# Attention values made as columns with their sums by products with ones, and a new order of loads and side work, in a decoder block on one core

## The diff under test

The products with the values now give 32 columns, 16 of values and 16 zeros or the other way round, so that two heads accumulate to one block of columns as the projection wants them; a second set of products with ones gives the sums in the same layout. The copy, the two sets of transposes and the division in rows fall away: a reciprocal and a multiplication of 128 x 224 elements take their place. W2 is loaded behind all the stacks; half of each weight's absolute sum goes from VectorE to ScalarE, that of W2 to slot 4, and the totals from slot 2 to the end of slot 5 (TOTALS = HB + 1). GpSimd's second root (1, 0) now stands behind one chunk, root (1, 1) behind six. The normalization of elements 4 and 5 goes to ScalarE, and the biases of values are spread among the remainders.

```diff
+        V_ORDER = (2, 0, 3, 1, 4, 5, 6, 7)
+        TOTALS = HB + 1
@@ SyncE
             for unit in range(len(UNITS)):
                 for side, j in ((0, 0), (0, 1), (1, 0), (0, 2), (1, 1), (1, 2)):
                     stack(unit, side, j)
-                if unit == 0:
-                    ffn_weights(1)
+            ffn_weights(1)
@@ GpSimd
+            pool.memset(sum_s[:, 0::2, :], 1.0).then_inc(vones_ok, 1)
+            pool.memset(sum_s[:, 1, :], 0.0).then_inc(vones_ok, 1)
+            pool.memset(v_s[:, :, :, 1, :], 0.0).then_inc(vones_ok, 1)
...
-            ternary(0)
+            pool.wait_ge(thr_ok, 2)
+            ternary(0, (0,))
             inverse_root(1, 0)
-            ternary(1)
+            ternary(0, (1, 2, 3))
+            ternary(1, (0, 1))
             inverse_root(1, 1)
+            ternary(1, (2, 3))
@@ ScalarE
+            def weight_sum(i):
+                w, n = (w1_s, w2_s)[i], KD * F // 2
+                act.wait_ge(ld_w[i], 16)
+                act.activation(low_s[:, i, :].bitcast(BF16), w[:].rearrange("p a b -> p (a b)")[:, n:2 * n], ACT.Abs,
+                               accum_out=wsum[:, i, 1:2]).then_inc(wsa_ok, 1)
...
+            weight_sum(0)
+            shift_out(0)
...
-            def values_out(b):
-                act.wait_ge(pv_ok, NG * b + NG)
-                after(act, op_ok, b)
-                act.copy(ov_s[:], banks[OV][:, 0:NG * S].rearrange("p (g s) -> p g s", g=NG)).then_inc(ov_ok, 1)
...
             def a_slot(b):
-                if b >= 2:
-                    values_out(b - 2)
                 if b >= 1:
-                    for g in range(NG):
+                    for g in range(NG - 1):
                         probs(b - 1, g)
                 if b >= 2:
                     heads_out(b - 2)
-                shift_out(b)
+                if b >= 1:
+                    probs(b - 1, NG - 1)
+                    shift_out(b)
+                if b == HB:
+                    weight_sum(1)
@@ VectorE
-            weight_sum(0, 1)
             for b in range(HB, B - 2):
                 add_value_bias(b)
...
             def divide(b):
-                dve.reciprocal(rec_s[:], o[:, :, DH]).then_inc(rec_ok, 1)
-                dve.tensor_tensor(o_s[:].rearrange("p (h d) -> p h d", h=NH), o[:, :, 0:DH],
-                                  rec_s[:].unsqueeze(2).to_broadcast([S, NH, DH]), ALU.mult).then_inc(o_ok, 1)
+                dve.wait_ge(pv_ok, NG * b + NG)
+                after(dve, otl_ok, b)
+                dve.reciprocal(den_s[:], banks[OV][:, KD * S:2 * KD * S]).then_inc(den_ok, 1)
+                dve.wait_ge(den_ok, b + 1)
+                dve.tensor_tensor(banks[SMALL][:, 0:KD * S], banks[OV][:, 0:KD * S], den_s[:], ALU.mult).then_inc(o_ok, 1)
             def a_slot(b):
-                if b >= 3:
-                    residual(b - 3)
+                if b == TOTALS + 1:
+                    weight_totals()
...
-                if b == 1:
-                    weight_sum(1, 0)
...
-                if b == 1:
-                    weight_sum(1, 1)
+                if b == HB:
+                    weight_sum(1, 0)
                 if b >= 2:
-                    heads_low(b - 2)
-                if b == 2:
-                    weight_totals()
+                    residual(b - 2)
@@ TensorE
             def values(b, pair):
...
-                for g in (2 * pair, 2 * pair + 1):
-                    for i in range(GH):
-                        mm = pe.matmul(banks[OV][QUAD * i:QUAD * i + DH + 1, S * g:S * g + S], v_s[:, b, GH * g + i, :],
-                                       pt_s[:, g, i, :], start=True, stop=True)
+                for odd in range(2):
+                    g = 2 * pair + odd
+                    for n, left in ((pair, lambda i: v_s[:, b, GH * pair + i, odd:odd + 2, :]),
+                                    (KD + pair, lambda i: sum_s[:, odd:odd + 2, :])):
+                        for i in range(GH):
+                            mm = pe.matmul(banks[OV][QUAD * i:QUAD * i + QUAD, S * n:S * n + S],
+                                           left(i).rearrange("p c d -> p (c d)"), pt_s[:, g, i, :],
+                                           start=(odd == 0 and n == pair), stop=(odd == 1 and n > pair))
                     mm.then_inc(pv_ok, 1)
-            def values_to_rows(b):
-                for g in range(NG):
-                    mm = pe.transpose(banks[OP][0:S, P * g:P * g + P], ov_s[:, g, :], eye_s[:])
-                mm.then_inc(op_ok, 1)
-            def heads_to_columns(b):
-                for k in range(KD):
-                    mm = pe.transpose(banks[SMALL][:, S * k:S * k + S], o_s[:, P * k:P * k + P], eye_s[0:S, 0:S])
-                mm.then_inc(otp_ok, 1)
             def weight_sums():
-                pe.wait_ge(ws_ok, 4)
+                pe.wait_ge(ws_ok, 2)
+                pe.wait_ge(wsa_ok, 2)
+                pe.wait_ge(x1_ok, TOTALS - 1)
             def a_slot(b):
...
                 scores(b, 3)
                 if b >= 1:
                     scores_t(b - 1, 3)
-                if b >= 2:
-                    heads_to_columns(b - 2)
                 if b >= 1:
                     values(b - 1, 0)
-                if b == 2:
-                    weight_sums()
+                if b >= 2:
+                    project(b - 2)
                 shift_to_columns(b)
                 if b >= 1:
                     values(b - 1, 1)
-                if b >= 2:
-                    project(b - 2)
+                if b == TOTALS:
+                    weight_sums()
```

More of the change, by code:

```diff
@@ L91, in build @@
         bqk_s = sb("bqk_s", [P, 4])
-        bv_s = sb("bv_s", [S, D])
         bout_s = sb("bout_s", [S, D])
@@ L105, in build @@
         x1_s = sb("x1_s", [S, B, D])
+        bv_s = x1_s[:, B - 1, :]
         with ExitStack() as rows:
@@ L120, in build @@
         tmp = sb("tmp", [S, 2, B])
-        v_s = sb("v_s", [S, B, NH, DH + 1])
+        v_s = sb("v_s", [S, B, NH // 2, 3, DH])
+        sum_s = sb("sum_s", [S, 3, DH])
         nmax = sb("nmax", [S, 2, NH])
         pt_s = sb("pt_s", [S, NG, GH, S])
-        ov_s = sb("ov_s", [P, NG, S])
-        rec_s = sb("rec_s", [S, NH])
-        o_s = sb("o_s", [S, D])
         ot_h = sb("ot_h", [P, KD, S], F32R)
@@ L135, in build @@
         p2t_s = sb("p2t_s", [CP, CC, S])
+        with ExitStack() as slots:
+            den_s = sb("den_s", [P, KD * S], F32, slots)
         yt_h = sb("yt_h", [P, KD, S], F32R)
@@ L209, in build @@
         rest_ok = sems("rest_ok0 rest_ok1 rest_ok2 rest_ok3 rest_ok4 rest_ok5 rest_ok6")
-        warm_ok, ones_ok, vones_ok, mask_ok, ovz_ok = sems("warm_ok ones_ok vones_ok mask_ok ovz_ok")
-        eps_ok, away_ok, dev_ok, mid_ok, set_ok, begin_ok, xna_ok = sems(
-            "eps_ok away_ok dev_ok mid_ok set_ok begin_ok xna_ok")
+        warm_ok, ones_ok, vones_ok, mask_ok = sems("warm_ok ones_ok vones_ok mask_ok")
+        eps_ok, away_ok, dev_ok, mid_ok, set_ok, begin_ok, xna_ok, wsa_ok = sems(
+            "eps_ok away_ok dev_ok mid_ok set_ok begin_ok xna_ok wsa_ok")
         st_ok, mv_ok, var_ok, root_ok, proot_ok, xn_ok = sems("st_ok mv_ok var_ok root_ok proot_ok xn_ok")
@@ L221, in build @@
         woh_ok, wol_ok, otl_ok, ytl_ok = sems("woh_ok wol_ok otl_ok ytl_ok")
-        st_p, exp_ok, pv_ok, ov_ok, op_ok, rec_ok, o_ok, otp_ok, ot_ok, ao_ok, x1_ok = sems(
-            "st_p exp_ok pv_ok ov_ok op_ok rec_ok o_ok otp_ok ot_ok ao_ok x1_ok")
+        st_p, exp_ok, pv_ok, den_ok, o_ok, ot_ok, ao_ok, x1_ok = sems("st_p exp_ok pv_ok den_ok o_ok ot_ok ao_ok x1_ok")
         xr_ok, xtp_ok, xt_ok, ttp_ok, tt_ok, s2_ok, sc_ok, nm2_ok, e2_ok, r2_ok = sems(
@@ L261, in build @@
         V_BANK = (4, 5, 2, 3, 4, 5, 7, 5)
-        V_FREE = (0, 0, 0, 0, 1, 2, 0, 6)
-        OV, OP, SMALL, AO = 4, 5, 6, 7
+        V_ORDER = (2, 0, 3, 1, 4, 5, 6, 7)
+        V_FREE = (0, 0, 0, 0, 2, 4, 0, 6)
+        OV, SHIFT, SMALL, AO = 4, 5, 6, 7
         XT, TT, SC, YY, PT, CO = 0, 0, 1, 2, 3, 5
@@ L273, in shift_bank @@
         def shift_bank(b):
-            return banks[OP if b else SMALL][0:NH, 0:S]
+            return banks[SHIFT if b else SMALL][0:NH, 0:S]
         HIDDEN_BANK = [HID[f % 2] for f in range(FB)] + [(*HID, CO)[f % 3] for f in range(FB)]
@@ L360, in _, with ternary @@
         def _(pool):
-            def ternary(i):
-                pool.wait_ge(thr_ok, 2)
+            def ternary(i, chunks):
                 w, t = ((w1_s, w1_r), (w2_s, w2_r))[i]
@@ L366, in ternary @@
                 tf = t[:].rearrange("p a b -> p (a b)")
-                for c in range(KD * F // TC):
+                for c in chunks:
                     n = KD * F // TC * i + c
@@ L413, in _ @@
                 weight_low(c)
-            pool.memset(v_s[:, :, :, DH:DH + 1], 1.0).then_inc(vones_ok, 1)
             weight_low(4)
@@ L422, in _ @@
             pool.wait_ge(ld_c, 16 * 4)
-            pool.wait_ge(xn_ok, B - 2)
-            pool.wait_ge(mid_ok, 2)
```

(151 more changed lines are left out.)

## The program it belongs to

```python
# x: (8, 112, 256); ctx_1024: (8, 375, 256); 16 heads of 16
def attn(x):                        # sparse band mask
    q, k, v = split(x @ w_qkv + b_qkv)
    scores = where(mask, einsum('bhid,bhjd->bhij', q, k) * dh ** -0.5, -inf)
    out = einsum('bhij,bhjd->bhid', softmax(scores), v)
    return out @ w_out + b_out
def xattn(q_in, ctx):               # one head of 256
    y = softmax(masked(q_in @ Wq.T @ (ctx @ Wk.T).T / 16)) @ (ctx @ Wv.T)
    return y
def ternary(w):                     # values -1, 0, 1
    scale = mean(abs(w))
    return clip(round(w / scale), -1, 1)
def ffn(x):
    return gelu(x @ ternary(W1).T + b1) @ ternary(W2).T + b2

x = x + attn(layernorm(x))
x = x + xattn(layernorm(x), ctx_1024)
x = x + ffn(layernorm(x))
```

## Baseline

| stretch of the profiled execution | length us | PE busy | DVE busy | ACT busy | POOL busy |
|---|---|---|---|---|---|
| 7 to 28: first norm, queries, keys, values | 21.00 | 19.79 | 16.41 | 15.77 | 9.73 |
| 34 to 39: slot 1 | 5.00 | 4.90 | 4.65 | 2.75 | 4.85 |
| 55.65 to 61.55: one steady slot | 5.90 | 5.90 | 4.32 | 3.07 | 5.82 |
| 89 to 124: cross attention, start of the feed-forward | 35.00 | 35.00 | 23.55 | 18.35 | 11.54 |
| 132 to 152: end of the feed-forward | 20.00 | 16.92 | 9.89 | 7.57 | 0.74 |

### One profiled run, no edit

One profiled execution on the slowest core, in us unless ns is written; L12 is line 12 of the kernel. 1 busy time (PEld: TensorE's weight loads), 2 busy tenths in 40 slices (PEclk: granted clock), 3 DMA queues, 4 the chain that ended last, 5 costly groups with the idle time before them and its releaser, 6 DMA issues.

```text
span 151.9 us, 3827 instructions
## 1 busy us (share of the span) xinstructions
PE 144.1 (95%) x1427; PEld 123.7 (81%) x1427; DVE 102.9 (68%) x260; ACT 78.0 (51%) x176; POOL 74.3 (49%) x111
## 2 busy tenths in 40 slices
PE   6989989869999999999999999999999999999893
PEld 2458959758988989989877988988889988989792
DVE  0569985799857768769746675767577478649721
ACT  0687588615546455454637334443447977159200
POOL 3307462799210899997999967115510133010000
PEclk9999999999999999999999999999999999999999
DMA  4999747899996698733333100210011100030011
GB/s 112 356 307 360 262 124 180 305 231 231 223 212 146 202 259 200 262 132 132 131 130 136 59 0 0 63 35 15 15 30 30 35 2 0 4 101 35 0 69 69
DMA packets 11882, 19.73 MB, mean 130 GB/s; under 512 B 1972, under 2 KB 8820, under 8 KB 11608
## 3 DMA queue, kind: packets, MB, share of 16 engines
q1 hardware_dynamic: 11128, 18.53, 42.9%
q10 hardware_dynamic: 704, 0.90, 2.1%
q0 software_dynamic: 32, 0.07, 0.1%
HBM read 12.15 MB, written 0.92 MB: 86 GB/s over the span
## 4 chain that ended last, share of the span: by engine, by line
PE 71%; DVE 13%; DMA 4%; ACT 4%; issue 3%; POOL 2%; SPq 1%; ACTq 0%; DVEq 0%
PE bank L1069 12%; PE bank L1085 10%; PE bank L1161 7%; PE bank L1351 7%; PE bank L1308 7%; PE bank L1199 5%; DMA wk_s<-wk 4%; PE bank L1369 4%; PE bank L1188 4%; PE bank L1362 3%; DVE nmax L849 3%; PE bank L1177 3%; PE bank L1207 2%; POOL part_s L410 2%; PE bank L1297 2%
## 5 line engine op out<-in xcount | busy, mean ns | idle before, releaser
L557 ACT ACTIVATE pt_s<-bank 112x448 f32<-112x448 f32 x32 | 16.5, 542 | 15.8 <-PE bank L1188 15.7
L849 DVE TENSOR_REDUCE nmax<-bank 112x4 f32<-112x448 f32 x32 | 18.3, 615 | 0.4 <-PE bank L1177 0.4
L456 POOL TENSOR_TENSOR x_s<-x_s,b_s 112x256 f32<-112x256 f32 x8 | 5.8, 728 | 21.7 <-DVE x_s L927 16.2
L371 POOL TENSOR_SCALAR low_s<-w_s,thr 128x512 f32<-128x512 f32 x8 | 12.6, 1581 | 5.3 <-DMA k_st<-part_s 5.3
L689 DVE BATCH_NORM_STATS2 stats<-x_s 112x6 f32<-112x256 f32 x24 | 9.6, 422 | 6.1 <-DMA x_s<-x 5.6
L372 POOL TENSOR_SCALAR w_s<-w_s,thr 128x512 f32<-128x512 f32 x8 | 12.6, 1571 | 0.0
L410 POOL TENSOR_TENSOR part_s<-rest_s,part_s 128x448 bf16<-128x448 f32 x8 | 8.3, 1038 | 8.3 <-ACT part_s L479 8.3
L1161 PE MATMUL bank<-k_st,q_st 96*112 96x112 bf16 x128 | 11.9, 215 | 0.4 <-issue 0.4
L1308 PE MATMUL bank<-p2t_s,ctx_r 125*128 125x112 f32 x96 | 12.0, 275 | 0.0
L1161 PE MATMUL bank<-q_st,k_st 96*112 96x112 bf16 x128 | 11.9, 215 | 0.0
L1188 PE MATMUL bank<-ms_s,sel_s 128*112 128x112 bf16 x128 | 11.9, 215 | 0.0
(11 more groups left out here) (138 smaller groups left out, 366.0 us busy)
## 6 DMA issues: line engine op xcount, KB each, us to landing
ctx_t<-ctx_cols SPq DMA_DIRECT2D x4, 750.0 KB, 17.8
ctx_r<-ctx_rows SPq DMA_DIRECT2D x4, 750.0 KB
w_s<-w_t SPq DMA_DIRECT2D x2, 1024.0 KB, 8.4
q_st<-part_s SPq DMA_DIRECT2D x12, 112.0 KB, 4.1
k_st<-part_s SPq DMA_DIRECT2D x12, 112.0 KB, 3.6
q_st<-part_s SPq DMA_DIRECT2D x6, 224.0 KB, 5.6
k_st<-part_s SPq DMA_DIRECT2D x6, 224.0 KB, 7.2
x_s<-x SPq DMA_DIRECT2D x2, 448.0 KB, 6.5
```

Of the source, the lines that this page charges most:

```text
L371: pool.tensor_scalar(low_s[:, c % 2, :], wf[:, sl], thr[:, 2, i:i + 1], None, ALU.is_lt).then_inc(low_ok, 1)
L557: act.activation(pt_s[:, g, :, :], banks[2 + g % 2][0:S, 0:GH * S].rearrange("p (h s) -> p h s", h=GH), ACT.Exp, scale=DH ** -0.5).then_in ...
L849: dve.tensor_reduce(nmax[:, b % 2, GH * g:GH * g + GH], banks[score_bank(b, g)][0:S, 0:GH * S].rearrange("p (h s) -> p h s", h=GH), AX.X, ...
```

## Measured

The kernel now needs 3.8% more time.

The changed kernel took 160.47 us, median of four runs (159.97 to 163.45; TensorE's clock dropped in the run of 163.45, and the comparison leaves it out), against 154.34 us before: ratio 1.0376, 95% interval 1.0321 to 1.0431. The profiled execution took 159.97 us, with a span of 158.2 us. The prediction was 158.5 us, between 155.6 and 159.9: the direction was right, and the time lies above the range.

The account below looks back on a forecast made before the run. TensorE was taken to bound the kernel nearly throughout. With slot 5 ending +0.5 us later and GpSimd's late root delaying normalization 4 by about 4.4 us, 154.3 + 4.3 gave about 158.6; predicted 158.5 us, between 155.6 and 159.9.

Parts of the forecast that it names:

- the end of slot 5: When the weight sums are totalled: 62.4 us before the change, forecast at 62.9 us, from 1.0 + 4 x 0.28 - 1.6 = +0.5.
- GpSimd's chain: Ternary weights after the totals: start near 64.2 us, six chunks of 4.48 us and two roots of 3.83, end near 98.7.
- the doubled products with the probabilities: TensorE, each attention slot: two pairs of products with the probabilities rise from 1.02 to 2.04 us.
- the gain at the start: TensorE idles 1.95 us between 28 and 34 us; moving W1's sum to ScalarE wins back 1.0 to 2.4, say 1.6.
- 1.0 us more in slot 1: Slot 1 has none of the removed transposes yet, so it pays the whole 1.02 us of extra products.
- about 0.3 us more a slot: Net extra TensorE work in each attention slot after slot 1, entered in the sum as 4 x 0.28 us.
- The price of a slot: TensorE per slot: transposes of 0.44 and about 0.3 us removed, products up from 1.02 to 2.04 us.
- The second root: On GpSimd, behind six chunks and the first root, ending near 98.7 us; the normalization of element 4 waits for it.
- totals and thresholds: Step between the end of slot 5 and GpSimd's start near 64.2 us, put at about 1.3 us.
- TensorE's longer work: Extra products, about 2 us net by cross attention, said to hide inside the wait for GpSimd's second root.
- the 4.4 us by which GpSimd's root was to slip: Normalization of element 4 and TensorE's transposes behind it slip about 4.4 us; TensorE, full to 124 us, gives nothing back.

## Looking back

### Why the prediction was right in direction and too low

The main cause of the 6 us: two paths to the normalization of element 4, in cross attention, became 5.8 and 6.3 us longer at once. One is TensorE's own: the new division, a reciprocal of 128 x 224 sums on VectorE, takes 1.55 us an element and holds each attention slot, and TensorE stopped for 1.54 us in slot 5, by the times of its instruction packets for want of instructions. The other is GpSimd's: its ternary weights now wait for totals at the end of slot 5, and the inverse root that the normalization needs stands behind six of its chunks. With a copy in place of the reciprocal, thresholds that need no totals and the context loads held back, all three at once, the kernel took 154.93 us against 153.96 before, so that about 5 of the 6 us are gone. Fewer of them return less: at a granted clock of 1.00, where the changed kernel took 160.0 to 160.7 us, starting GpSimd early alone took 160.5, the copy alone 159.1 and 159.2, the held loads alone 158.7 to 159.0, the copy with an early GpSimd 156.9 to 157.4, and the copy with held loads 156.7 and 157.6. So each of the three counts once others are away: with GpSimd early the copy takes off 3.2 us, with both of these the held loads take off 2.3, and with the copy and the held loads the early GpSimd takes off about 2. These are runs of three series, in which the kernel before took 153.6 to 154.3 us, so that steps of half a microsecond between them are not to be read.

- Right: GpSimd's chain. From the first chunk to the end of the second root it was put at 34.5 us; it took 34.7 (65.63 to 100.37 us). The normalization behind it waited 1.54 us for it and began at 100.50 instead of 94.23 us; the profiled execution became 6.2 us longer (159.97 against 153.75 us).
- Right: the doubled products with the probabilities lengthen TensorE's work. Two pairs went from 1.0 to 1.9 us, where 2.0 was forecast.
- Too small: the gain at the start. 1.6 us was put down; slot 1 began 2.8 us earlier (30.95 for 33.73 us). VectorE's half of the sum of W1, 1.21 us, no longer stood in front of its row maxima there; how the rest of the gain came about was not tested.
- The step that failed: the end of slot 5, and with it the start of GpSimd's chain, was put at 62.9 us, and it came at 64.0. It was added up from 1.0 us more in slot 1, "about 0.3 us more a slot" behind it, and the 1.6 us won at the start. The price of a slot counted the products and transposes on TensorE and left the division as it was, though the diff replaces a reciprocal of 112 x 16 (254 ns before) by one of 128 x 224. That took 1547 ns, four times the 380 ns of a copy of the same shape; the slots became 6.6 us instead of 5.9, 0.41 us of it an open wait for the division. This error and the too small gain at the start nearly cancel, which is luck. What remains is the stop of 1.54 us in slot 5, which the sum had at nothing. The division of that slot was done at 59.9 us, and the products behind it began at 61.22 us; without the stop slot 5 would have ended near 62.8 us (an estimate from these two rows). With the context loads held back three runs took 158.7 to 159.0 us, close to the forecast of 158.5.
- The second root, then, ended at 100.4 instead of 98.7 us. Of these 1.7 us, 1.1 are the late end of slot 5; totals and thresholds took 1.6 us for 1.3, and the chain 0.2 us more. That is about the 2 us by which the forecast was short.
- Also wrong: that TensorE's longer work, put at 2 us by then, hides inside the 4.4 us by which GpSimd's root was to slip. TensorE was itself 5.8 us late one step earlier (transposes of the cross probabilities at 99.22 instead of 93.40 us) and waited 0.30 us. The forecast named the path that ended last, but a second one was nearly as late, and 1.6 us of it are two waits at the start of cross attention (0.53 us for ScalarE, 1.04 us for VectorE) that no run took away.
- Not foreseen at all: the stop. The same instruction of slot 5 waited 1.54, 2.44, 2.36 and 1.97 us in four kernels with the context loads in their old place. With the loads held back it left that place; in the one profile of that kernel, of a run of 162.77 us, a stop of 2.85 us stood in slot 3 instead, under the load of W2. The link from refill to stop is by time (a packet of the instruction queue 3 us before each end, and that packet some 4 us earlier in the two profiles of the copy with held loads, where slot 5 had no stop) and by the loads; no row of the trace names it.

What stays open is how the 5 us split between reciprocal, stop and GpSimd: they overlap, the reciprocals and the stop also delay the totals, and the run with loads held back and GpSimd early but the reciprocals kept was not made.

### What to carry to other kernels

Price each operation of a diff on every engine by a row of the same operation and a like number of elements a partition; the row of a plain operation does not stand in for a reciprocal. When side work is moved later, follow its consumer to the first step that waits for it, and find the second path that ends at the same place, since taking one away then returns little. When an engine stops with no wait in its program, compare the times of the instruction queue's packets with the loads around them. And when a sum comes out near the truth, check its terms one by one: here two errors of about a microsecond cancelled.

### What the runs showed of the hardware

- A reciprocal from PSUM on VectorE: 1547 ns for 128 x 224, against 380 ns for a copy and 400 ns for a multiplication of that shape, and 254 ns for 112 x 16. The Trainium skill, "VectorE: DVE Perf Modes", section "Walkthrough: the 8-slice pipeline in each mode", says that the reciprocal is an iterative divide with a repeat count of 8; the trace agrees in kind, with a factor of 4.
- TensorE stopped for 1.5 to 2.9 us with no wait of the program or of the profile that accounts for it, each time until about 3 us behind a 16 KB packet of the instruction queue q8, which came some 3 to 5 us later than in profiles without that stop, while loads kept the DMA engines busy. That it waited for instructions is inferred. The Trainium skill, "Runtime: NRT & Kernel Launch", section "Instruction fetch mechanics", has refills in 16 KiB blocks through a DMA queue of the sequencer's own, mostly hidden; the size agrees with 0.21 MB in 13 packets, and here, if the inference is right, some were not hidden.
- After stops of 2.44, 2.36 and 2.85 us TensorE's granted clock fell to 0.50, the level of 1.2 GHz, in the stretches of 62 to 64, 64 to 66 and 50 to 52 us; after those of 1.54 and 1.97 us it stayed at 1.00. The runs of the copy alone at a mean clock of 0.989 took 161.7 and 162.4 us, those at 1.00 took 159.1 and 159.2.
